# A half table's one-hots: one comparison of two broadcast operands in place of four with a scalar per partition

## The edit

Per half table, the four comparisons of 256 elements with a scalar per partition become one comparison of 4 x 256 elements. One operand is the ids, repeated over the 4 chunks; the other is the 4 row numbers of the partition, each repeated over 256 samples. The semaphores, the order of the work and the data written stay as they are.

```diff
-                    for c in range(HC):
-                        chunk = c2 * HC + c
-                        last = nc.vector.tensor_scalar(onehot[0:TP, (NHOT * par + t) % 2, c2, c, :],
-                                                       hot_ids[0:TP, t, :], row_number[0:TP, chunk:chunk + 1], None,
-                                                       ALU.is_equal)
-                    last.then_inc(onehot_ready, 1)
+                    nc.vector.tensor_tensor(
+                        onehot[0:TP, (NHOT * par + t) % 2, c2, :, :],
+                        hot_ids[0:TP, t, :].unsqueeze(1).to_broadcast([TP, HC, UNIT]),
+                        row_number[0:TP, c2 * HC:(c2 + 1) * HC].unsqueeze(2).to_broadcast([TP, HC, UNIT]),
+                        ALU.is_equal).then_inc(onehot_ready, 1)
```

## What the kernel has to compute

```python
e = jnp.stack([tbl_0[ids[:, 0]], ..., tbl_25[ids[:, 25]]], axis=1)          # 2048 x 26 x 128
combined = jnp.concatenate([dense_features[:, None, :], e], axis=1)         # 2048 x 27 x 128
interactions = jnp.einsum('bnd,bmd->bnm', combined, combined)
z = jnp.concatenate([dense_features, interactions[:, _TRIU_I, _TRIU_J]], axis=1)
h = jnp.concatenate([z, r_dense_features], axis=1)
h = jnp.maximum(h @ W_top1 + b_top1, 0.0)                                   # 607 -> 512
h = jnp.maximum(h @ W_top2 + b_top2, 0.0)                                   # 512 -> 256
y = h @ W_top3                                                              # 256 -> 1
```

## Where the time went without the edit

| | |
|---|---|
| time, median of 3 runs | 460.39 us (456.4, 462.13, 460.39) |
| span of the profiled execution | 457.4 us (its own time is not listed apart from the three above) |
| busy: TensorE matmul / weight load | 369.6 us (81%) / 353.3 us (77%) |
| busy: VectorE / ScalarE / GpSimd | 215.8 us (47%) / 220.1 us (48%) / 317.7 us (69%) |
| mean granted TensorE clock | 0.932 of full speed |
| chain that ended last, by engine | DMA 38%, PE 35%, DVE 12%, SPq 10% |

### One profiled run, no edit

How to read it: one execution, slowest core, us unless ns; L and a number is a source line. 1 busy time by engine, 2 the same in 40 slices (tenths; PEclk the granted TensorE clock), 3 DMA queues, 4 the chain that set the end, 5 groups by cost and what they waited for, 6 DMA issues and landing times.

```text
span 457.4 us, 7553 instructions
## 1 busy us (share of the span) xinstructions
PE 369.6 (81%) x2690; PEld 353.3 (77%) x2690; DVE 215.8 (47%) x602; ACT 220.1 (48%) x359; POOL 317.7 (69%) x311
## 2 busy tenths in 40 slices
PE   0057680899689995999499978999499968999896
PEld 0046670899689995998499977998499967999896
DVE  1067633683176706590377316680558316671330
ACT  1023390465436552665356452655266542655652
POOL 5777747577777777777778877777777777787000
PEclk9999796799979998999889997999889997999999
DMA  5646644335513562436433461447333551432221
GB/s 82 152 171 191 179 82 94 68 80 112 112 52 89 116 112 60 94 90 116 95 79 76 90 116 46 98 98 113 80 82 87 111 113 43 100 85 53 39 43 24
DMA packets 30003, 42.60 MB, mean 93 GB/s; under 512 B 8840, under 2 KB 22992, under 8 KB 29754
## 3 DMA queue, kind: packets, MB, share of 16 engines
q0 software_dynamic: 9728, 19.94, 21.6%
q1 hardware_dynamic: 20250, 22.32, 20.5%
HBM read 36.58 MB, written 5.65 MB: 92 GB/s over the span
## 4 chain that ended last, share of the span: by engine, by line
DMA 38%; PE 35%; DVE 12%; SPq 10%; issue 3%; ACT 2%; DVEq 0%
DMA hot_ids<-ids_by_table 25%; PE quads L386 17%; DVE onehot L531 7%; DMA feats<-table 6%; DMA gram_scratch<-gram 6%; PE sums L420 6%; DVE gram L510 5%; PE sums L363 4%; PE sums L365 4%; SPq L292 3%; PE turned L351 3%; SPq L255 3%; SPq L249 2%; SPq L264 1%; DMA z<-gram_scratch 1%
## 5 line engine op out<-in xcount | busy, mean ns | idle before, releaser
L328 POOL DMA_INDIRECT rows<-table,ids_now x266 | 276.7, 1040 | 91.6 <-issue 80.0
L531 DVE TENSOR_SCALAR onehot<-hot_ids,row_number 125x256 fp32r<-125x256 int32 x448 | 134.1, 367 | 118.3 <-DMA hot_ids<-ids_by_table 116.0
L386 PE MATMUL quads<-feats 128*123 128x108 f32 x1024 | 130.5, 290 | 47.8 <-DVE gram L510 44.4
L386 PEld LDWEIGHTS quads<-feats 128*123 128x123 f32 x1024 | 126.4, 205 | 51.3 <-DVE gram L510 47.0
L363 PE MATMUL sums<-onehot,hot_hi 125*128 125x256 f32 x448 | 120.0, 303 | 33.4 <-DVE onehot L531 33.4
L640 ACT ACTIVATE gram<-quads 27x216 f32<-27x216 f32 x128 | 70.7, 552 | 111.2 <-PE quads L386 110.2
L363 PEld LDWEIGHTS sums<-onehot,hot_hi 125*128 125x128 f32 x448 | 90.0, 201 | 34.8 <-issue 34.6
L365 PE MATMUL sums<-onehot,hot_lo 125*128 125x256 f32 x448 | 116.0, 294 | 0.0
L510 DVE COPY gram<-quads 27x216 f32<-27x216 f32 x128 | 68.4, 534 | 60.2 <-PE quads L386 58.5
L365 PEld LDWEIGHTS sums<-onehot,hot_lo 125*128 125x128 f32 x448 | 90.3, 201 | 0.0
L603 ACT ACTIVATE feats<-turned 128x512 f32<-128x512 f32 (+1 forms) x80 | 84.1, 1053 | 0.7
(11 more groups left out here) (29 smaller groups left out, 70.0 us busy)
## 6 DMA issues: line engine op xcount, KB each, us to landing
hot_ids<-ids_by_table SPq DMA_DIRECT2D x8, 875.0 KB
rows<-table,ids_now POOLq DMA_INDIRECT x266, 3.8
feats<-table SPq DMA_DIRECT2D x7, 500.0 KB
gram_scratch<-gram SPq DMA_DIRECT2D x16, 182.0 KB
z<-gram_scratch SPq DMA_DIRECT2D x48, 58.5 KB
gram_scratch<-gram SPq DMA_DIRECT2D x16, 84.5 KB
gram_scratch<-gram SPq DMA_DIRECT2D x16, 78.0 KB
dense_t<-dense_by_dim SPq DMA_DIRECT2D x8, 128.0 KB, 2.6
```

Source lines behind the costliest of these rows:

```text
L328: nc.gpsimd.indirect_dma_start(out=rows[:, a, f, :], out_offset=None, in_=tables[t], in_offset=bass.IndirectOffsetOnAxis(ap=subtile_ids[:, ...
L386: last = nc.tensor.matmul(quads[0:MROWS, b % 2, g, 0:4 * NF], rows_of, four[:, :, 0:NF], start=True, stop=True)
L531: last = nc.vector.tensor_scalar(onehot[0:TP, (NHOT * par + t) % 2, c2, c, :], hot_ids[0:TP, t, :], row_number[0:TP, chunk:chunk + 1], Non ...
```

## Measured

The kernel now needs 9.9% more time.

| | before | after |
|---|---|---|
| time, median | 459.7 us (4 runs, 456.4 to 462.1) | 506.4 us (4 runs, 500.2 to 507.1) |
| ratio to before | | 1.099 (95% interval 1.091 to 1.108) |
| profiled execution: time, span | span 457.4 us | 507.05 us, span 504.2 us |
| busy: VectorE / GpSimd | 215.8 / 317.7 us | 212.5 / 377.4 us |
| mean granted TensorE clock | 0.932 | 0.898 |

What follows compares the result with a forecast made beforehand. GpSimd's gathers, VectorE, the id broadcast and TensorE were taken to run at nearly one pace, GpSimd almost without slack. Held gathers would add 13 to 73 us, partly absorbed; 25 us was taken, giving 485 us, range 458 to 525.

Steps and rivals of the forecast that it cites:

- VectorE gains nothing: VectorE's comparisons: four of 256 take 1.20 us, the nearest two-tensor operation of 1024 elements 1.225 us, so no gain there.
- GpSimd has almost no slack: Gather loop on GpSimd: 276.7 us busy, 80.0 us of issue gaps, only 11.6 us of remaining idle time a wait.
- a two-tensor operation stops the gather that begins inside it: GpSimd beside VectorE: a gather of 0.95 us alone took 1.77 us, ending 0.81 us after the two-tensor subtraction.
- the subtractions: VectorE's two-tensor operations used as evidence: one began at 29.68, lasted 1.23 us, and a gather began inside it.
- The bounds: Gather loss on GpSimd per unit of 256 samples: 5.2 us if let in after each operation, 13.9 us if shut out.
- a value near the lower bound: Added time over seven units: 25 us taken from 13 to 73 us, giving 485 us.
- the 6.49 us gather: The gather at 249.31 on GpSimd before the change, cited as shut out until the run ended.
- some is absorbed: Part of the 13 to 73 us added on GpSimd is absorbed by rows gathered ahead; no separate size given.
- The rival: Broadcast operands do not hold GpSimd, today's long gathers vanish: about 452 us; faster by over 2% 0.10, within 2% 0.20.
- GpSimd's saved time comes back: Gather loop on GpSimd: 3.4 us per unit come back in part, giving about 452 us.
- the 485 taken as likeliest: Whole kernel: predicted time 485 us, with slower by over 2% given 0.70.

Runs made afterwards that it cites:

- run 11: Not a run label: in "of such a run 11 were held", 11 counts the held gathers among 12 in the kernel before.

## Afterwards

### Why the prediction was right

The main cause: while merged comparisons follow each other without a break, a gather of GpSimd stands still, up to 7.4 us at a time, and GpSimd had no slack to make it up. Its gathers averaged 1.236 us in place of 1.040 and the kernel took 506.4 us in place of 459.7. Three runs show it. With the comparison as changed, but each one waiting for the end of the one before it, the gathers averaged 1.036 us and the kernel took 464.2 us. With the comparison as changed, but five of the 19 gathers per 128 samples left out, gathers were held as long as ever (7.43 us) and the kernel took 454.2 us. With a maximum that reads one tensor in place of the comparison, in the same unbroken runs of 1.2 us operations, they averaged 0.946 us and it took 459.6 us. This last run changed the kind of operation too, so the part of the second tensor by itself is not shown apart.

- That VectorE gains nothing, within 0.03 us per half table, was right. The comparisons took 130.2 us in all where they had taken 134.1, 0.035 us less per half.
- That GpSimd has almost no slack was right. Of the 11.6 us that its loop waited for ids before, 1.1 us was left after. With the five gathers left out it waited 49.4 us, and the loss was gone.
- That a two-tensor operation stops the gather that begins inside it was right for operations of 1024 elements, and read from the subtractions in the start-up of the kernel before. The Trainium skill's page "SBUF — State Buffer", section "Who interferes with whom", has the rule that a VectorE instruction with two SBUF inputs contends with a GpSimd instruction that reads SBUF. The trace agrees for the merged comparison: 1.236 us per gather with two tensor inputs, 0.946 with the one-tensor maximum. The size counts as well: four two-tensor comparisons of 256 elements per half left the gathers at 1.036 us. Of VectorE's two-port modes the same section says that whoever issues first has the shared ports for that whole instruction and the other is blocked; here, behind two-tensor comparisons, a gather stayed out for six instructions in a row, 7.39 us, and the measurement decides.
- The bounds were 5.2 us of stretching per unit, if GpSimd gets in after each operation, and 13.9, if it is shut out until the run ends. They held, at 77.7 / 7 = 11.1 us per unit. The prediction then took a value near the lower bound, 25 us of the 13 to 73 us added, and gave no row for it, although the 6.49 us gather that it names pointed to the upper one. That is the term that was mis-sized: the gathers of the loop took 52.1 us more, and the kernel 46.7 us. In the runs of six and in the pairs right behind a copy GpSimd was shut out to the end (stretched by 6.5 us, and mostly by 1.4 to 2.0 us); in pairs that followed a wait it got in after the first operation or lost nothing, apart from two gathers that began as the second operation did (1.96 us each).
- That some is absorbed was right, but little was. The gathers took 52.1 us more in the loop and 7.6 us more in the 38 gathers ahead of it; 10.5 us of waits for ids vanished, and the last gather began 49.5 us later (472.8 for 423.3 us). From there to the end it took 2.7 us less. That makes 46.8 us, the difference of the spans.
- The rival was that the broadcast operands do not hold GpSimd, today's long gathers vanish too, and the time is about 452 us. Its condition was met only with the one-tensor maximum, and there the time stayed at 459.6 us. Its step that failed is that GpSimd's saved time comes back: the 25 us became waiting (35.0 us for ids). The page before had a sign of it: the chain that ended last ran through the DMA of the hot ids, some 16 us in each unit, and through no gather.

So 506.4 us lies in the range of 458 to 525, above the 485 taken as likeliest: the mechanism was right, and the width of the range made up for the size.

### What to carry to other kernels

Before putting several VectorE operations into one, look at what GpSimd does at that time. In this kernel a 1.2 us operation that reads two tensors kept a gather out, and six in a row kept it out to their end, which VectorE's busy time, 3 us lower than before, does not show. What counts is whether GpSimd has slack: in the kernel before it waited for ids for 11.6 us in all, and the holding cost 46.7 us; with fewer gathers the same holding was free (454.2 us). Where the operand must be a tensor, a wait on the operation before it was a cheap break: it cost 0.13 us per operation in the run of six and brought the kernel from 506.4 to 464.2 us.

### What the runs showed of the hardware that was not expected

- A two-tensor operation of 256 elements, four in place of one, did not shut GpSimd out in runs of 24 (gathers of 1.03 us, 464.2 us in all), though it overlaps its successor by 0.07 to 0.08 us as the long one does (409 ns long and (8.12 - 0.41) / 23 = 0.335 us from start to start; 1.208 and (6.86 - 1.21) / 5 = 1.130 us for the long one). In pairs of halves behind a copy the same short operations did hold a gather, 3.46 us in the step shown. What lets a gather in between short ones and not between long ones was not found.
- Before the change too, some runs of single-scalar comparisons held a gather, only ones that began right behind a copy. The two runs of 24 that held one to their end took 6.35 us; those that let all gathers through took 7.4. A single-scalar comparison of 1024 elements took 0.746 us, less than 1024/256 = 4 times the quarter of a microsecond at which short ones followed each other, and held gathers when two followed without a gap. In the loop of the kernel before, the place where the gather began tells them apart: of the 12 gathers that began from 0.42 us before to 0.16 us after the start of such a run 11 were held (2.00 to 7.09 us), and every other one that met such a run took 0.94 or 0.95 us. Why that is so stays open, and the two-tensor comparisons of 256 elements do not follow it: five gathers that began 0.04 or 0.05 us before a run behind a copy were not held.
- A memset on VectorE between two operations that overlap is no break for GpSimd (504.3 us); a semaphore wait on the operation before is (464.2 us).
- In the changed kernel TensorE stood without a matmul from 201.8 to 215.9 us, waiting for rows, and its mean granted clock from 204 to 212 us was 0.56, close to the lower of its two levels (1.2 of 2.4 GHz); over the span it was 0.898 for 0.932. The lookup matmuls took 312 and 302 ns for 303 and 294. All matmuls together kept TensorE busy for 372.7 us in place of 369.6, so by the time of the matmuls the lower clock is at most a small part of the 46.7 us.
